# Decoding 20 instead of 16 of 33 weight-table chunks on TensorE in a four-sequence decoder layer

## The edit

Chunks 16 to 19 (gate and up of the ninth and tenth column blocks) move from the second way to the first, and MERGE is a new list.

```diff
-ONEHOT = 16
+ONEHOT = 20
 PICKED = CHUNKS - ONEHOT
 GROUPS = 4
...
 MERGE = (
-    "eeeAAdAeAeeAAAAAAAAAwAdAeeeeddAAdAmdeemdAmmmeeeeAmmmAAmmedemdeemAeeddeemmAmmmAAmedemdemdemmemeAAeemwemedAmmmee"
+    "eAeeAeAAeewAAAAAAAAAwddAAeedeeAeeeAAeeeeeedmwdmeeemmAmeedeAmmAAmmmeemAemedemeemeAdmmmAAmmmdeAedemmmeeeeAmememA"
...
```

More of the change, by code:

```diff
@@ L60 @@
-    "zhhzzhzhzzhzzzzhhhhzhzhzzzzhzhzhiiiiiiiiiiiiiiiiiiiiiiiiiiiiiiiiiiiiiiiiiiiiiiiiiiiiiiiiiiiiiiiiiiiiiiiiiiiiii"
-    "iiiii")
+    "eAeeAeAAeewAAAAAAAAAwddAAeedeeAeeeAAeeeeeedmwdmeeemmAmeedeAmmAAmmmeemAemedemeemeAdmmmAAmmmdeAedemmmeeeeAmememA"
+    "emmmeeememdmeemememeememmememmmemmeemeeewweeweeeeewBeBweBeweeBeeddBBeweBweeBeedwBwBeewwBeedwweeBweweeweeewBBww"
+    "wwwwwwwwwwwwweeBwwwewwwewwwnewewndddnBdewewBnenBewnnwwwewweenwneewwwBBnwnweeeweBnewwneeneeBwwnnwweewnBwwnwwdwd"
+    "wdwedwddwdwdBdBwdnddwwdwddnddddndwddddndddwnBwnwndwddddBwnnwwwdddddwnnddddnddwfdwndndddnndddnfddffnddddfdffffd"
@@ new lines @@
+    "fddndnddddddddndxdnfffffffnnnnfffffffffxxxfxxffffxxxxxxxxxCfxfxffCCfxfCCCCCCfCCxffCxxxffCCxfxxCxCxxxfxfxxxxxxx"
+    "offCfxCoxxfxfoxxoxfxfxxxoxfxxoxffCxxooxofxxfoxfxofxxfCoxxCxfoxxCfxoxfxoxxfoofCxxxfCoxxxCxofxxxxxxxooCoffffyoff"
+    "oxxofoxCoxxxooooffxxxoofoofofoyyoooooooyxffyyffDyyDyggDygggggygyyyyDDDgyDgDDDyDggyggggyyyDygggyDgyyDyggyyyyyDD"
+    "ggyygyypypggyppypgpggDDygygyyyDgpyDgpgygypyyyypygyyppDDygyygpygpgpggpyypgpgDDypypyygygggDpgpgDygyyypygygpgygyD"
+    "yygpgyyyygggpypygggyyyggppypgyggppgppygppgypzgypyyygyyzygzppppppzygggzgzggzzggzzzhzzzzzhhhhhzhzhhzhzhzhhhhhzhz"
@@ L64, in prepare_steps @@
+    "hhhzhzhzhzhzzhzzzhhhhzzzhhhzzhhzzhhzzzhhzhhzzzhzzzhhzhzhzzhzhzzhhzhzhzhhhzhhzzhhhhzhhhzhzhzhzzzzzzhzzzhzzhhzzz"
+    "zzhzzzhhhzzhhhzzzzhhzzzzhhhhiiiiiiiiiiiiiiiiiiiiiiiiiiiiiiiiiiiiiiiiiiiiiiiiiiiiiiiiiiiiiiiiiiiiiiiiiiiiiiiiii"
+    "i")
 def prepare_steps(b):
```

## The program it belongs to

```python
x = x + attn(layernorm(x))            # linear attention with sine/cosine features, 16 heads
x = x + smooth_quant_mlp(layernorm(x), side, ctx)   # int8-like quantised products
def ghost_linear(x, idx, lut):
    w = lut[idx]                      # idx: (1376, 512) twice and (512, 1376), values 0..15
    return jnp.einsum('bsh,oh->bso', x, w)
h = silu(ghost_linear(y, gate_idx, lut)) * ghost_linear(y, up_idx, lut)   # y = layernorm(x)
x = x + ghost_linear(h, down_idx, lut)
```

## Baseline

| what | value |
|---|---|
| time, median of 3 runs | 890.96 us (888.21 to 891.46) |
| the profiled execution: its time / its span | 891.64 us / 889.8 us |
| TensorE matmul busy | 807.1 us, 91% |
| VectorE busy | 556.8 us, 63% |
| ScalarE busy | 335.5 us, 38% |
| chain that ended last: TensorE / VectorE | 82% / 11% |
| VectorE, masks of the first way (L817) | 256 in 57.0 us |
| VectorE, bit masks of the second way (L745) | 51 in 20.8 us |
| VectorE, lowest bit (L734) | 0.42 us each |
| VectorE, low part (L769) | 0.77 us each |

### Its profile

How to read it: one execution, slowest core, us unless ns; L and a number is a source line. 1 busy time by engine, 2 the same in 40 slices (tenths; PEclk the granted TensorE clock), 3 DMA queues, 4 the chain that set the end, 5 groups by cost and what they waited for, 6 DMA issues and landing times.

```text
span 889.8 us, 13401 instructions
## 1 busy us (share of the span) xinstructions
PE 807.1 (91%) x5520; PEld 402.3 (45%) x5520; DVE 556.8 (63%) x1042; ACT 335.5 (38%) x534; POOL 182.3 (20%) x103
## 2 busy tenths in 40 slices
PE   1789999979997258999999999999999999999988
PEld 0344444434444134454555545455554454544443
DVE  4856588997888988867546657656654644631110
ACT  4443235654335877444322224423320322222210
POOL 0033330023002020223333102344400121102210
PEclk9999999999999558999999999999999999999999
DMA  8211113331212200222212242020234000230011
GB/s 263 95 42 34 34 43 98 104 84 47 49 25 73 83 24 22 95 95 60 60 49 83 82 158 83 12 60 13 60 108 166 13 24 25 83 106 1 1 36 59
DMA packets 58155, 58.95 MB, mean 66 GB/s; under 512 B 21257, under 2 KB 36234, under 8 KB 58094
## 3 DMA queue, kind: packets, MB, share of 16 engines
q1 hardware_dynamic: 58094, 58.10, 21.3%
HBM read 43.41 MB, written 14.68 MB: 65 GB/s over the span
## 4 chain that ended last, share of the span: by engine, by line
PE 82%; DVE 11%; ACT 2%; issue 2%; DMA 1%; POOL 1%; SPq 0%; POOLq 0%; DVEq 0%; ACTq 0%
PE cb L978 33%; PE fb L978 18%; PE cb L999 11%; PE fb L1041 3%; PE fb L1033 3%; DVE dec L761 3%; PE fb L1034 2%; PE qb L1106 2%; PE qb L1088 2%; PE fb L1050 2%; PE fb L1022 1%; DVE x3T L817 1%; PE qb L983 1%; PE qb L1073 1%; PE fb L1032 1%
## 5 line engine op out<-in xcount | busy, mean ns | idle before, releaser
L999 PE MATMUL cb<-x3T,down 128*128 128x512 f16 x512 | 123.3, 397 | 31.8 <-DVE x3T L817 26.5
L978 PE MATMUL cb<-down,hT 128*128 128x512 f16 (+1 forms) x462 | 103.5, 379 | 2.7 <-POOL hT L536 2.7
L523 POOL TENSOR_TENSOR rn<-rn,mhalf 128x24 f32<-128x24 f32 x16 | 67.3, 4204 | 171.1 <-DVE rn L847 171.0
L978 PE MATMUL cb<-x3T,gate_h 128*128 128x512 f16 (+1 forms) x312 | 95.0, 387 | 7.0 <-DVE x3T L953 6.0
L999 PEld LDWEIGHTS cb<-x3T,down 128*128 128x128 f16 x512 | 50.0, 101 | 97.5 <-issue 33.5
L536 POOL TENSOR_TENSOR hT<-sil,hT 128x512 f16<-128x512 f32 (+1 forms) x44 | 53.2, 1208 | 199.0 <-ACT hT L606 199.0
L978 PE MATMUL cb<-x3T,up_h 128*128 128x512 f16 (+1 forms) x312 | 92.9, 379 | 0.0
L978 PE MATMUL fb<-wqkv_h,xnT 128*128 128x512 f16 x256 | 83.6, 388 | 0.0
L761 DVE COPY_PREDICATED dec<-dec_mask,dec 128x2048 f32<-128x2048 uint16 (+8 forms) x51 | 74.3, 1456 | 0.7
L978 PEld LDWEIGHTS cb<-down,hT 128*128 128x128 f16 (+1 forms) x462 | 44.8, 98 | 55.4 <-POOL hT L536 3.2
L817 DVE TENSOR_SCALAR x3T<-down 128x512 f16<-128x512 f16 x256 | 57.0, 290 | 7.7 <-PE cb L999 7.4
(11 more groups left out here) (164 smaller groups left out, 1268.1 us busy)
## 6 DMA issues: line engine op xcount, KB each, us to landing
xa<-xperm SPq DMA_DIRECT2D x16, 256.0 KB, 3.2
xa<-xnat SPq DMA_DIRECT2D x4, 1024.0 KB, 5.2
x_dram<-xa SPq DMA_DIRECT2D x16, 256.0 KB, 2.2
sil<-x_dram SPq DMA_DIRECT2D x16, 256.0 KB, 2.7
out<-sil SPq DMA_DIRECT2D x16, 256.0 KB, 2.0
dec<-sideT SPq DMA_DIRECT2D x3, 1024.0 KB, 5.5
dec<-side SPq DMA_DIRECT2D x3, 1024.0 KB, 5.0
dec<-x_dram SPq DMA_DIRECT2D x3, 1024.0 KB, 5.2
```

Of the source, the lines that this page charges most:

```text
L523: nc.gpsimd.tensor_tensor(rn[:], rn[:], mhalf[:], ALU.pow).then_inc(rn_ready, 1)
L978: last = T.matmul(dst, a, b, start=start and n == 1, stop=stop and n == total)
L999: last = T.matmul(cb[:, a, :], diag[a][:, 4 * m + v, :], onehots[:, 4 * (g % 2) + v, :], start=m + v == 0, stop=4 * m + v == LUT - 1)
```

## Measured

Change in run time: +2.8%.

The kernel after takes 914.06 us (median of 4 runs, 913.74 to 917.29), the kernel before 890.55 us beside it: a ratio of 1.0276, with a 95% interval of 1.0246 to 1.0307. It is 23.5 us slower.

A forecast was written before the change was run, and what follows sets the result against it. TensorE was taken to bound the first and third stages, decoding on VectorE the second. 891 + 19 - 2 + 5 = 913, said as 912 us since more idle time may be filled; range 898 to 923 us.

The forecast's parts named there:

- TensorE bounds the first stage.: Up to 275 us TensorE bounds, busy 215.8 of 230 us from 45 us on; four added chunks add 28 us.
- its first term: First stage, up to 275 us: grows by 19 us, from 28 us of added matmuls with 9 us given back.
- I give back 9 us: First stage: 9 us of the added 28 us fit into TensorE's idle time, 14 us from 45 us on, 24 before.
- more one-hot steps early: First stage: with more one-hot steps early, part of the added matmuls fits TensorE's idle time; 9 us given back.
- The second stage keeps its eleven chunks.: 275 to 368 us, decoding bounds: all eleven down chunks stay behind the last one-hot matmul; some 2 us less.
- The third stage gets one column block more, 5 us.: From 368 us, TensorE bounds: one more column block of the last block, 24 matmuls, 5 us.
- +5 and -2: Terms of the sum: third stage 5 us longer by one column block, second stage 2 us shorter.
- The way to the other side: First stage follows VectorE, 12 us less, so 884 us; chance of faster by over 0.5%: 0.05.

## Review

### Why the prediction was right, and in what it was not

The time was forecast as 912 us and came out at 914.06, slower by 23.5 us where 21 was said.

**Main cause.** Four more one-hot chunks are 27.7 us of matmuls (128 at 216 ns) in a stage in which TensorE was already busy 215.8 of 230 us, and the decoding that left VectorE and ScalarE for it had cost next to nothing: with the moved chunks' decoding all but taken out of the kernel before (20.1 us of VectorE's busy time and 14.9 us of ScalarE's), and nothing put in its place, the time fell by 1.5 us, from 890.55 to 889.05 us. Up to the end of the first stage TensorE's busy time rose by 22.8 us and its idle time fell by 4.8 us; the difference is the 18 us that the stage grew by. In the kernel after TensorE idles 8.6 of the 248 us from 45 us to the stage's end; another order of the same steps could win back no more there, beside what TensorE idles before 45 us. This last step is read from the trace and not tried.

The table gives three stages of each kernel's profiled execution, in us: up to the start of the first high part of a down chunk, from there to the start of the last, and from there to the end. An execution can lie off the median: the one with the middle chunks cut took 910.1 us where the median is 913.2.

| kernel | first | second | third | median time |
|---|---|---|---|---|
| before | 275.7 | 92.2 | 522.0 | 890.55 |
| after | 293.4 | 90.3 | 528.2 | 914.06 |
| before, the four chunks' decoding nearly taken out | 270.6 | 92.2 | 523.2 | 889.05 |
| before with 20 one-hot chunks, steps exchanged in place | 328.2 | 92.2 | 523.3 | 944.33 |
| after, a quarter of the last four chunks' matmuls | 285.4 | 97.9 | 528.4 | 913.84 |
| after, a quarter of their masks | 291.7 | 90.2 | 528.4 | 913.08 |
| after, a quarter of both | 282.6 | 93.5 | 526.7 | 904.77 |
| after, a quarter of the matmuls of four chunks in the middle | 288.8 | 91.0 | 528.6 | 913.2 |
| after, the last four chunks nearly empty | 281.1 | 91.8 | 528.8 | 903.92 |
| after, the old order behind the first stage | 292.4 | 92.6 | 523.3 | 911.15 |
| after, both of the last two | 281.3 | 94.2 | 523.3 | 901.02 |

How the 23.5 us divide between the added work and the new order depends on the path. One path of measured steps is -1.5 us for the decoding that leaves, +12.0 us for the new order of the first stage with the four chunks nearly empty, +2.9 us for the new order behind it, and +10.1 us for the added chunks' work in the new order (903.92 to 914.06). In the old order, steps exchanged in place, the added chunks cost 55.3 us (944.33 - 889.05), and the new order then saves 30.3. The 12.0 us are not an idle change of order either. The new order puts 15 and a half one-hot chunks ahead of the transposes of sequence 0's quantised block, the old one 11. So with the last four chunks nearly empty the first of these transposes still comes at 221.0 us in place of 205.8, and the stretch to the last one takes 58.6 us, of which TensorE works only 48.7, at a granted clock of 0.86. In the kernel after it fills the same stretch, 69.3 of 71 us at 1.00.

**"TensorE bounds the first stage."** Half right. The busy share said so (97% of 45 to 293 us in the kernel after), and adding TensorE work did make the stage longer. But of 20.8 us of matmuls taken out of the last four one-hot chunks only 8.0 came back in the first stage, and of as much in the middle 4.6. At the end 0.2 and 0.9 us of them were left; masks alone gave 1.0 us, masks and matmuls together 9.3 us. Two things stood in the way. In the first stage other chains lie within some us of TensorE: the stretch between the transposes, 70.9 us in the kernel after, still takes 58.6 us when four of its four and a half one-hot chunks are nearly emptied. And the second stage took a lead back: with the matmuls alone cut it became 7.6 us longer. This step read a saturated engine as the only limit. For judging the removal of these matmuls it would have been 20 us wrong. Nor does it price an addition by itself: in the old order the same 27.7 us of matmuls made the first stage 52.5 us longer, and the time of 944.33 us lies outside the range of 898 to 923. The prediction took it for granted that the new list places the added steps well; that it does is a piece of luck in its first term.

The Trainium skill ("Perfetto Trace Analysis", section "Identifying the Most-Contended Engine") says of the engine with the highest occupancy: "Optimize this engine first." For TensorE it has the headroom judged by MFU and the busy share of its weight loads. By occupancy this is TensorE, 97% of 45 to 293 us in the kernel after; by its weight loads it stands at 47% (116.8 of 248 us), below VectorE's 70% (174.2 us). Here the measurement decides for neither alone: with 20.8 us less on TensorE the kernel took 913.84 us in place of 914.06, and with 48 of the 64 masks of the last four chunks left out on VectorE 913.08 us.

**"I give back 9 us" of idle time.** The size was nearly right and its source was not. The last one-hot matmul of the first stage comes 17.3 us later (291.6 in place of 274.3 us) for 27.7 us added, so 10.4 us were absorbed. TensorE's idle time up to the end of that stage fell only from 38.7 us (24.5 + 14.2) to 33.9 us (25.3 + 8.6), by 4.8 us. The other 5 us lie in busy time, which rose by 22.8 us, not 27.7: the granted clock between 45 us and the stage's end is 1.00 in place of 0.97, and a one-hot matmul took 384 ns in the mean in place of 397. Nothing was filled before 45 us, where the prediction's "more one-hot steps early" looked for a part: TensorE idles 25.3 us there after, 24.5 before. How much of the 5 us is the clock alone wasn't tried.

**"The second stage keeps its eleven chunks."** Right: the high parts of the down chunks run over 90.3 us in place of 92.2, 2 us less as forecast. The first of them waits for the last one-hot matmul on both sides, so the relief of VectorE could not reach them. With the old order put back behind the first stage they take 92.6 us again.

**"The third stage gets one column block more, 5 us."** Right: the third stage is 6.2 us longer (528.2 against 522.0 us). With the old order put back behind the first stage it takes 523.3 us, 4.9 less, while the second stage gets its 2 us back; the time fell by 2.9 us, which is what the prediction's +5 and -2 make together. All five kernels with the old order there have a third stage of 522.0 to 523.3 us, all six with the new one 526.7 to 528.8.

**The way to the other side**, that the first stage follows VectorE, gave 884 us. It was refuted by the relief alone being worth 1.5 us, although it took 20.1 us of VectorE's work away.

What stays open: why the stretch between the transposes takes 59 us with its chunks nearly empty was not tried; why the second stage becomes longer when it starts earlier was traced only in part (with the matmuls alone cut, VectorE waits 11.8 us there in place of 5.7, 3.0 of them for a load of indices); and that a better order for 20 chunks exists can't be excluded, since the orders tried span 911 to 944 us.

### What to carry to other kernels

Moving work to a free-looking way of computing pays only where the relieved engine ends the waits: take the work out alone, put nothing in its place, and see whether the time falls; here that one run showed that the relief was worth 1.5 us. A nearly full engine in a list of fixed order tells about what an addition costs if the order is fitted to it (18 us in the first stage here, 52.5 where the steps were only exchanged in place), but not what a removal gives, because the next chain may lie only a few us behind, and a later stage may take the lead back. Look which items of a stream may be done at which time: the chunks moved were those decoded in the hidden stage, and the eleven that hold VectorE for 90 us stayed where they were.

### What the runs showed of the hardware

Taking work from TensorE made its other work slower. From 250 us to the end of the first stage it has a granted clock of 1.00 in the kernel after (250 to 291 us, busy 40.2 of 41 us); with the matmuls of the last four chunks cut to a quarter it is 0.84 (250 to 283 us, busy 26.8 of 33 us), with the masks cut too 0.87 (250 to 280 us, busy 25.1 of 30 us). The chain of the latter run shows what that costs: two groups of the same 12 matmuls of 512 columns, the first behind a wait of 1.4 us,

```profile
258.70 4.00 PE fb L978 x12
263.02 2.70 PE fb L978 x12
```

The timeline of the same run shows the change within the first group: two matmuls start 0.43 us apart at first (259.03 and 259.46), the 1.2 GHz level, and the mean pace of the second group (2.70 us for twelve) is that of 2.4 GHz:

```profile
257.45 0.71 PE L983 MATMUL qb<-id,small 128*128 128x128 f32 x4 [1.42 <-DVE small L902]
...
258.63 0.61 PE L978 MATMUL fb<-wqkv_h,xnT 128*128 128x512 f16 x1
259.03 0.63 PE L978 MATMUL fb<-wqkv_l,xnT 128*128 128x512 f16 x1
259.46 1.06 PE L978 MATMUL fb<-wqkv_h,xnT 128*128 128x512 f16 x2
...
262.32 0.38 PE L978 MATMUL fb<-wqkv_h,xnT 128*128 128x512 f16 x1
```

The Trainium skill ("TensorE: Matmul & The Clock Gate", section "What's actually happening") puts it so: "the default state is throttled, and activity releases the throttle." The rows agree, with one matmul at 0.61 us before and 0.38 us after the rise. The other way round, the kernel after has a granted clock of 1.00 in the first stage where the kernel before has 0.97. It fits that the four added chunks, 27.7 us of matmuls, moved the last one-hot matmul by only 17.3 us; how much of the difference the clock makes wasn't tried.
